# Plain fp32 for the first eight fields of the third layer, the ones column's part after it, and dense operands padded to 128 rows

**Trace summary.** One profiled execution on the slowest core, in us unless ns is written; L12 is line 12 of the kernel. 1 busy time (PEld: TensorE's weight loads), 2 busy tenths in 40 slices (PEclk: granted clock), 3 DMA queues, 4 the chain that ended last, 5 costly groups with the idle time before them and its releaser, 6 DMA issues.

```text
span 683.2 us, 9554 instructions
## 1 busy us (share of the span) xinstructions
PE 632.8 (93%) x2505; PEld 460.2 (67%) x2505; DVE 563.6 (82%) x1177; ACT 517.2 (76%) x1687; POOL 310.6 (45%) x277
## 2 busy tenths in 40 slices
PE   0459999999999999999999999999999999999998
PEld 0127777777777777777777777777777777775583
DVE  0536888989898989888888989898989888899790
ACT  3036888878787888887888878787888887897693
POOL 5878446373636363646446373636361313001500
PEclk9999999999999999999999999999999999999999
DMA  7425413131212222222313131222222200401000
GB/s 255 122 59 146 98 35 91 32 82 35 65 55 60 57 69 51 66 61 51 75 35 91 32 74 43 59 59 65 53 69 49 62 11 5 152 2 32 0 1 0
DMA packets 68075, 42.01 MB, mean 61 GB/s; under 512 B 49563, under 2 KB 52635, under 8 KB 67638
## 3 DMA queue, kind: packets, MB, share of 16 engines
q1 hardware_dynamic: 61666, 38.43, 20.8%
q0 software_dynamic: 5120, 1.29, 2.0%
q10 hardware_dynamic: 1236, 1.70, 0.8%
HBM read 38.16 MB, written 1.94 MB: 59 GB/s over the span
## 4 chain that ended last, share of the span: by engine, by line
PE 75%; DVE 15%; issue 2%; POOL 2%; ACT 1%; DMA 0%; DVEq 0%
PE l L553 18%; PE l L554 16%; PE l L555 16%; PE l L511 13%; DVE cur L451 7%; DVE acc L479 5%; PE gm L520 5%; DVE cur_lo L437 2%; POOL looked L310 1%; PE gm L589 1%; PE l L567 1%; PE gm L587 1%; PE gm L586 1%; DVE cur_lo L492 1%; PE et L501 1%
## 5 line engine op out<-in xcount | busy, mean ns | idle before, releaser
L384 ACT ACTIVATE prod<-l,e_tile 128x128 f32<-128x128 f32 x1536 | 458.0, 507 | 113.1 <-PE l L555 94.0
L553 PE MATMUL l<-w_lo,cur_hi 128*128 128x512 f32 (+1 forms) x640 | 304.9, 476 | 12.2 <-DVE cur_lo L437 10.6
L479 DVE SCALAR_TENSOR_TENSOR acc<-l,e_tile,acc 128x128 f32<-128x128 f32 x704 | 203.6, 342 | 63.4 <-PE l L555 58.7
L212 POOL TENSOR_TENSOR rows<-rows 117x512 f32<-117x512 f32 (+1 forms) x105 | 136.2, 1297 | 244.2 <-PE l L511 243.9
L554 PE MATMUL l<-w_hi,cur_lo 128*128 128x512 f32 (+1 forms) x640 | 247.2, 386 | 0.0
L555 PE MATMUL l<-w_hi,cur_hi 128*128 128x512 f32 (+1 forms) x640 | 246.8, 386 | 0.0
L451 DVE TENSOR_REDUCE cur<-prod 128x64 f32<-128x1664 f32 x128 | 239.9, 1875 | 0.1
L310 POOL DMA_INDIRECT looked<-table,idx x160 | 159.1, 994 | 36.2 <-issue 28.8
L553 PEld LDWEIGHTS l<-w_lo,cur_hi 128*128 128x128 f32 x640 | 120.4, 188 | 67.1 <-issue 17.0
L554 PEld LDWEIGHTS l<-w_hi,cur_lo 128*128 128x128 f32 x640 | 120.7, 189 | 45.5 <-issue 25.5
L555 PEld LDWEIGHTS l<-w_hi,cur_hi 128*128 128x128 f32 x640 | 120.3, 188 | 24.4
(11 more groups left out here) (43 smaller groups left out, 179.9 us busy)
## 6 DMA issues: line engine op xcount, KB each, us to landing
rows<-scratch SPq DMA_DIRECT2D x368, 78.0 KB
looked<-table,idx POOLq DMA_INDIRECT x160, 2.6
rows<-f SPq DMA_DIRECT2D x1, 2496.0 KB, 9.5
e_block<-e_tile SPq DMA_DIRECT2D x128, 9.8 KB
gram<-f SPq DMA_DIRECT2D x1, 1280.0 KB, 8.3
gram<-f SPq DMA_DIRECT2D x1, 1216.0 KB, 11.1
scratch<-looked SPq DMA_DIRECT2D x16, 72.0 KB, 2.3
wt<-w_top ACTq DMA_DIRECT2D x1, 768.0 KB, 4.5
```

What stands on the lines that cost most here:

```text
L212: product(rows[0:k, 2 + NC1 + m % 2, :], rows[0:k, group % 2, :], rows[0:k, 2 + c, :], ALU.mult).then_inc(made, 1)
L384: last = nc.scalar.activation(prod[:, par, :, r * FB + j], l2[k % RING][:, j * M:(j + 1) * M], ACT.Copy, scale=e_tile[:, i % 2, q, f:f + 1])
L479: nc.vector.scalar_tensor_tensor(total, part, scale, acc[:, a, :], ALU.mult, ALU.add).then_inc(dve_products, 1)
L553: nc.tensor.matmul(out, hi, w1_lo[:, cols], start=True, stop=False)
```

**Old kernel.**

| what | before |
|---|---|
| time, median of 3 runs | 686.84 us |
| the profiled execution, time / span | 685.15 us / 683.2 us |
| TensorE matmul busy | 632.8 us (93%) |
| VectorE busy | 563.6 us (82%) |
| ScalarE busy | 517.2 us (76%) |
| GpSimd busy | 310.6 us (45%) |
| share of PE in the chain that ended last | 75% |
| share of VectorE in that chain | 15% |

**Computes.**

```python
e = stack([tbl_f[ids[:, f]] for f in range(39)], axis=1)      # (512, 39, 16) f32
x0 = xk = e
outs = []
for W in (f0, f1, f2):                                         # three layers, 128 outputs each
    z = einsum('bfd,bgd->bfgd', x0, xk).reshape(b, f * g, d)
    cur = einsum('bpd,pm->bmd', z, W)
    outs.append(cur); xk = cur
z = sum(concatenate(outs, axis=1), axis=-1)                    # (512, 384)
h = concatenate([z, dense_ctx], axis=1)                        # (512, 400)
h = maximum(h @ W_top1 + b_top1, 0.0)                          # (512, 512)
h = maximum(h @ W_top2 + b_top2, 0.0)                          # (512, 256)
y = h @ W_top3                                                 # (512, 1)
```

**Change tried.** The first eight fields of the third layer are one plain fp32 matmul each, without `cur_hi`, `cur_lo` and a split of their weights. The other 31 are split as before, with four chunks of weights in place of five. ScalarE's copy of the last `gram` tile comes after the last chunk's high part. The ones column's part of the first top layer comes after the third layer instead of ahead of it. The dense inputs and their weights are 128 rows instead of 16; GpSimd fills both tiles with zeros after the first layer's last use of them, and the loads wait for that.

```diff
@@ -57,9 +57,11 @@
 GRAM_AFTER = 0
 GRAM_COPY = 1
 
+PLAIN = 8
 SPLIT_FIELDS = 8
 W1_PARTS = [slice(0, 20 * M), slice(20 * M, F * M)]
-W2_CHUNKS = [slice(f * M, min(F, f + SPLIT_FIELDS) * M) for f in range(0, F, SPLIT_FIELDS)]
+W2_CHUNKS = [slice(f * M, min(F, f + SPLIT_FIELDS) * M) for f in range(PLAIN, F, SPLIT_FIELDS)]
 
 
 def fields(b):
@@ -125,9 +127,10 @@
         ws_b = gram[0:KC, 32:34, :].rearrange("p a b -> p (a b)")[:, 0:NC1 * M]
 
 
         w2 = rows[:, 0:10, :].rearrange("p a b -> p (a b)")[:, 0:F * M]
-        dense = rows[0:NDENSE, 10, :]
-        wt1_dense = ws[0:NDENSE, 0:H1]
+        dense = rows[:, 10, :]
+        wt1_dense = ws[:, 0:H1]
         w2_hi, w2_lo = w1_hi, w1_lo
         early = prod[:, 0, :, :].rearrange("p m s -> p (m s)")
         late = prod[:, 1, :, :].rearrange("p m s -> p (m s)")
@@ -149,6 +152,7 @@
         w2_in = sem("w2_in")
         weights_in = sem("weights_in")
         dense_in = sem("dense_in")
+        dense_zero = sem("dense_zero")
         top_in = sem("top_in")
         idx_made = sem("idx_made")
         gathered = [sem(f"gathered_{r}") for r in range(LOOKED)]
@@ -286,8 +290,9 @@
             sp.wait_ge(layer1_chunks, NG * NC1)
             sp.wait_ge(e_turned, NG)
             sp.dma_start(w2, f2).then_inc(w2_in, 16)
-            sp.dma_start(wt1_dense, w_top1[3 * M:, :]).then_inc(dense_in, 16)
-            sp.dma_start(dense, dense_t).then_inc(dense_in, 16)
+            sp.wait_ge(dense_zero, 2)
+            sp.dma_start(wt1_dense[0:NDENSE, :], w_top1[3 * M:, :]).then_inc(dense_in, 16)
+            sp.dma_start(dense[0:NDENSE, :], dense_t).then_inc(dense_in, 16)
             sp.wait_ge(cur2_made, HALVES * (NT - 1))
             sp.dma_start(wt2, w_top2.rearrange("(c p) n -> p c n", p=P)).then_inc(top_in, 16)
             sp.wait_ge(y_copied, 1)
@@ -327,6 +332,9 @@
                         gather(i + LOOKED, q)
                     ahead = ahead[2 - c % 2:]
 
+            pool.wait_ge(layer1_chunks, NG * NC1)
+            nc.gpsimd.memset(dense, 0.0).then_inc(dense_zero, 1)
+            nc.gpsimd.memset(wt1_dense, 0.0).then_inc(dense_zero, 1)
             for c, cols in enumerate(W2_CHUNKS):
                 pool.wait_ge(w2_hi_made, c + 1)
                 nc.gpsimd.tensor_tensor(w2_lo[:, cols], w2[:, cols], w2_hi[:, cols].bitcast(F32),
@@ -395,11 +403,13 @@
             act.wait_ge(layer2_bank, NT * NB)
             for c, cols in enumerate(W2_CHUNKS):
                 nc.scalar.copy(w2_hi[:, cols], w2[:, cols]).then_inc(w2_hi_made, 1)
-                if c < 2:
-                    copy_gram(NT - 2 + c)
+                if c == len(W2_CHUNKS) - 2:
+                    copy_gram(NT - 2)
+            copy_gram(NT - 1)
             act.wait_ge(gram_copied, NT)
-            for f in range(F):
-                wait(act, z3_fields, f - 2)
+            for f in range(PLAIN, F):
+                if f >= PLAIN + 3:
+                    act.wait_ge(z3_fields, f - 2)
                 nc.scalar.copy(cur_hi[:, f % 3, :], gram[:, f, :]).then_inc(gram_hi_made, 1)
             act.wait_ge(z3_fields, F)
             nc.scalar.copy(z3, gm[:, :]).then_inc(z3_copied, 1)
@@ -487,8 +497,8 @@
             for h in range(HALVES):
                 reduce_products(NT - 1, h)
 
-            for f in range(F):
-                dve.wait_ge(gram_hi_made, f + 1)
+            for f in range(PLAIN, F):
+                dve.wait_ge(gram_hi_made, f - PLAIN + 1)
                 nc.vector.tensor_tensor(cur_lo[:, f % 3, :], gram[:, f, :], cur_hi[:, f % 3, :].bitcast(F32),
                                         ALU.subtract).then_inc(gram_lo_made, 1)
 
@@ -577,17 +587,20 @@
             gram_tile(NT - 1)
             top1(wt1_dense, dense, chunks=range(2, H1 // P))
             pe.wait_ge(gram_copied, NT)
-            top1(wt1[:, 1, :], gram[:, F, :])
-
-            for f in range(F):
+            pe.wait_ge(w2_in, 16)
+            for f in range(PLAIN):
+                nc.tensor.matmul(gm[:, :], w2[:, f * M:(f + 1) * M], gram[:, f, :], start=(f == 0),
+                                 stop=False).then_inc(z3_fields, 1)
+            for f in range(PLAIN, F):
                 cols = slice(f * M, (f + 1) * M)
-                pe.wait_ge(w2_lo_made, f // SPLIT_FIELDS + 1)
-                pe.wait_ge(gram_hi_made, f + 1)
-                nc.tensor.matmul(gm[:, :], w2_lo[:, cols], cur_hi[:, f % 3, :], start=(f == 0), stop=False)
+                pe.wait_ge(w2_lo_made, (f - PLAIN) // SPLIT_FIELDS + 1)
+                pe.wait_ge(gram_hi_made, f - PLAIN + 1)
+                nc.tensor.matmul(gm[:, :], w2_lo[:, cols], cur_hi[:, f % 3, :], start=False, stop=False)
                 nc.tensor.matmul(gm[:, :], w2_hi[:, cols], cur_hi[:, f % 3, :], start=False, stop=False)
-                pe.wait_ge(gram_lo_made, f + 1)
+                pe.wait_ge(gram_lo_made, f - PLAIN + 1)
                 nc.tensor.matmul(gm[:, :], w2_hi[:, cols], cur_lo[:, f % 3, :], start=False,
                                  stop=(f == F - 1)).then_inc(z3_fields, 1)
+            top1(wt1[:, 1, :], gram[:, F, :])
             pe.wait_ge(z3_copied, 1)
             top1(wt1[:, 2, :], z3, stop=True)
             pe.wait_ge(top_in, 16)

```

**Forecast.** The prediction took TensorE to bound the tail: 6.9 us for plain fields, 21.4 for split ones and 3.4 for the ones column make 31.7 in place of 33.7 us, 2.0 us less, so 684.9 us, range 683.8 to 686.4.

**Outcome.** Faster: a run takes 0.52% less time than it did.

The changed kernel takes 682.83 us, the median of 10 runs (681.72 to 684.36); the kernel before took 686.48 us in 10 runs beside it (684.21 to 688.33). The ratio is 0.9948 with a 95% interval of 0.9933 to 0.9963, so 3.6 us less, between 2.5 and 4.6 us.

A forecast was written before the change was run, and what follows sets the result against it.

The forecast's parts named there:

- All that the change can win: From the ones column's matmuls at 634.88 us to z3's part at 668.61 us: all possible gain lies in these 33.7 us.
- take as many columns and so as long: Dense matmuls padded to 128 rows: claimed to take as long as on 16 rows, while keeping the clock up.
- The stretch itself: Ones column's matmuls to z3's part: 6.9 us plain fields, 21.4 split, 3.4 ones column; 31.7 instead of 33.7 us.
- ScalarE's copy of z3: Between the third layer and the next matmul: a gap of about 0.8 us, which the ones column's matmuls now cover.
- TensorE bounds the tail: From 634.88 to 668.61 us: TensorE sets the time, with three losses of about 1.6, 0.9 and 0.8 us.
- the half clock: Behind the 16-row matmuls: granted clock 0.50 for about 3.1 us, costing about 1.6 us.
- the wait for the low part: Ahead of 642.70 us: TensorE waits about 0.9 us for VectorE; eight plain fields give the casts about 7 us lead.
- Few rows bring the clock down, and padding keeps it up: At the dense matmuls: 16 rows lower the clock, costing about 1.6 us; padded ones keep it up.
- The fall in spite of the padding: Clock falls all the same: gain shrinks to about 0.4 us, time 686.4 us; chance one in four.
- The clock stays low through all plain fields: Clock falls behind the dense matmuls and stays low: plain fields take 6.9 us more, time about 691.7 us.
- GpSimd's fills cost nothing: Two fills for the padding come while GpSimd is idle and DMA has time; counted as nothing.

**Why the prediction was right about the direction and too small.**

**The main cause of the outcome.** The third layer's fields were all split: ScalarE rounds each to a high part, VectorE subtracts that to get a low part, and TensorE needs both. What sets the time from the last copy of `gram` to TensorE's third low part before the change is this chain, and not TensorE. Start, length, piece:

```profile
632.96 0.43 ACT gram L368
633.39 2.73 ACT w_hi L397 x3
636.12 0.53 ACT cur_hi L403
636.67 5.98 DVE cur_lo L492 x3
642.70 0.50 PE gm L589
```

That is three casts of weights, the cast of field 0 and three low parts of 2.0 us each. The change runs eight fields under this chain that need none of it. Two pairs of runs price these plain fields. With the padding (the dense inputs and their weights on 128 rows, filled with zeros), and the ones column's part ahead of the third layer, the kernel took 686.65 us with all 39 fields split and 683.95 us with eight plain (ratios to the kernel before 1.0001 and 0.9956): 3.1 us. With the padding, and the ones column's part behind the third layer, it took 688.87 us with all fields split and 682.83 us with eight plain, which is the changed kernel (1.0023 and 0.9948): 5.2 us. The second price is higher since without plain fields nothing is left for TensorE under the chain, and since the clock then stays at 0.50 for 6.7 us, which costs 2.5 us. So most of the 3.6 us comes from the head start that the plain fields give, though they cost TensorE 1.4 us more themselves (0.86 against 0.69 us a field). The rest pays only behind it: the padding alone gave nothing (686.65 us beside 687.11, ratio 1.0001, 0.9986 to 1.0015), and moving the ones column's part gives 0.6 us with plain fields.

One part of the change was not run alone: ScalarE's copy of the last `gram` tile now comes behind all casts of weights. With one chunk fewer it lets the low parts begin 6.8 us behind the start of the tail (the first of the last six records of the first top layer on `z1`, 626.62 us; before 626.90) in place of 9.8. After the change the third low part is done at 638.26 us and TensorE takes it at 642.53, so by estimate the low parts would be in time even if they began 3 us later. In the first pair of runs above this order changes together with the fields.

Point by point:

- *All that the change can win lies between the ones column's matmuls and z3's part of the top layer, since the loop ahead is untouched.* This is the step that failed. Of the 3.0 us that the tail became shorter, 0.8 lie ahead of this stretch and 0.3 behind it, and both were counted as nothing.
- *The padded matmuls "take as many columns and so as long".* This is why the 0.8 us were missed. A matmul itself takes as long, but the passages between 16 and 128 rows cost 0.1 to 0.2 us each, because the next weights aren't loaded ahead. The four passages were 0.7 us; 0.1 us more is the clock, which had fallen before the stretch began. Without the padding the rest of the change was 2.6 us faster than before and not 3.6 (the intervals overlap), and its trace has a tail 0.7 us longer, in just these places.
- *The stretch itself falls from 33.7 to 31.7 us, 2.0 us less.* The traces have 33.73 and 31.79 us, 1.9 us less. This sum was right, with its prices: 0.86 us for a plain field (16 records in 6.87 us) and 0.69 for a split one.
- *ScalarE's copy of z3 costs a gap of 0.8 us.* Right to 0.1 us in size, but not in its parts. In the trace of before the gap is 0.66 us (667.95 to 668.61), and the eight records behind it take 3.70 us in place of 3.43, as the first of them has nothing running ahead of it. These 0.3 us lie behind the stretch and were not counted. With the ones column's part put back ahead, the tail was 0.9 us longer.
- *TensorE bounds the tail: the half clock costs 1.6 us, the wait for the low part 0.9 us, the gap 0.8 us.* As a sum for the whole change this works, and as a list of causes it is wrong. From 632.96 to 642.70 us ScalarE and VectorE bound it, and the low clock lay under their chain: with the padding alone TensorE only waited longer, and the clock then fell behind the wait. One can't add the first two as if each could be had by itself.
- *Few rows bring the clock down, and padding keeps it up.* With twelve extra matmuls on 16 rows, 24 records took 20.29 us at a clock of 0.50, with TensorE busy throughout. At the place of the dense matmuls the clock fell in three of four traces with 16 rows, and in none of four with 128. It did not fall with eight such records and plain fields behind them, so how often it falls there is open. The fall in spite of the padding, given one chance in four, came at this place in none of the four.
- *The clock stays low through all plain fields, 691.7 us.* It did not come. Even behind the 24 records on 16 rows the clock was back at 1.00 some 3 us into the plain fields.
- *GpSimd's fills cost nothing.* No cost shows: two fills of 0.5 us at 589.4 us, where GpSimd was idle, and the last six z1 records begin at 626.62 us, before at 626.90.

The predicted 684.9 us, with a range of 683.8 to 686.4, misses the measured 682.83 by 2.1 us. Of these, 0.4 are the starting point: the forecast counted from 686.84 us, a median of three runs, and the ten runs beside the change have 686.48. The other 1.7 are the gain, 3.6 us in place of 1.9. Not counted were the 0.8 us ahead of the stretch and the 0.3 us behind it; 0.3 us of the two traces' difference lie ahead of the tail, where the change does nothing but the fills, and the last 0.3 us are within the interval of the measurement.

**What to carry to other kernels.**

A phase that splits its operands into high and low parts has a start-up chain over other engines; give TensorE work that needs none of it first, even work that is dearer by itself, as long as the chain lasts. Before pricing a loss on TensorE, look whether a wait for another engine follows it: if so, avoiding the loss only lengthens that wait. And when a matmul on few rows stands among full ones, price the passages and not only the matmul; here filling the missing rows with zeros got rid of them. Work that stood under such a chain is not free to move: with all fields split, the ones column's part moved behind the third layer was among what made the kernel slower than before.

**What was not expected of the hardware.**

- Granted clock and busy time part: TensorE at 2.00 us busy in every 2.00 us, on 16 rows, has a clock of 0.50 for more than 20 us (with twelve extra matmuls on 16 rows). The Trainium skill, "TensorE: Matmul & The Clock Gate", section The HAM clock gate, says that the clock follows how busy the array has been. With rows that are 100% busy and a clock of 0.50, busy time in the profile is not the measure of it here.
- Falls of the clock also followed short waits. Waits of 1.0 and 1.5 us with three matmuls between them were followed by 3.4 us at 0.50 in the kernel with the padding alone. With all fields split the clock fell as a third wait began, behind waits of 0.8 and 1.8 us, and stayed at 0.50 for 6.7 us. A single wait of 0.7 us in the kernel before was followed by none.
- The four passages between 16-row and 128-row matmuls cost 0.7 us together, 0.1 to 0.2 us each by the starts of the records.
